# Pair attention with wide maxima, its first rows made one stage earlier, and a five-product second projection

## The diff under test

- Slot tiles: the 176 hidden units are 128 and a tail of 48. The tail is now written twice, into columns 0 to 47 and 64 to 111 of the second transposed block. After the transpose, rows 0 to 63 of the 16-bit block keep the high half and rows 64 to 127 are replaced by the low half. The down weights have the tail's rows twice as well. The tail then needs two products (by the weights' high and low halves), so a tile has five products instead of six. VectorE runs two operations in place of one in `expert_hidden`, and two in `expert_lo`.
- Maxima: two heads' scores now fill 1024 columns over two banks, and one reduction handles them. A step has two reductions instead of four. The exponentials' scores have two banks instead of three. Transposed maxima, transposed numerators and transposed outputs share one bank, with waits between them.
- `keep_busy` issues sixteen matmuls once per step ahead of the first half of `products`, into that half's own bank, instead of six after each half.
- First rows: tiles 0 and 1 are normalised for block b in the last round of block a, and stored to DRAM there.

```diff
+            for p in range(2):
+                sp.wait_ge(xhat_ok, GT * GROUPS + p + 1)
+                sp.dma_start(y_dram[p].rearrange("r s q -> s r q"), xhat[:, p, :]).then_inc(y_out, 16)
+            sp.wait_ge(y_out, 32)
...
-                if not last:
-                    used = (xhat_ok, GT * i + GT)
-                    ln_rstd(nc, pool, mv, rstd, half[:, :], ln_mv, GT * i + 2 * GT, ln_add, i + 2, ln_rs, SETUP, waits=[used])
+                used = (xhat_ok, GT * i + GT)
+                ln_rstd(nc, pool, mv, rstd, half[:, :], ln_mv, GT * i + 2 * GT, ln_add, i + 2, ln_rs, SETUP, scale=S_Y if last else 1.0, waits=[used])
...
+                if last:
+                    dve.wait_ge(x_new, GT)
+                ln_statistics(nc, dve, tiles(0 if last else i + 1), mv, stats, ln_st, ln_mv, i + 1, SETUP)
                 pT_lo(HKV - 1)
-                if not last:
-                    dve.wait_ge(xtr, 2 * i + 2)
+                dve.wait_ge(xtr, 2 * i + 2)
+                if last:
+                    dve.wait_ge(ln_rs, i + 2)
+                    for j in range(2):
+                        ln_normalise(nc, dve, tiles(0)[j], xhat[:, j, :], mv, rstd, j, xhat_ok)
+                else:
                     normalise(i + 1)
...
-        B = [ctx.enter_context(nc.psum_tensor(f"b_bank{n}", [P, 512], F32)) for n in range(8)]
+        M = [ctx.enter_context(nc.psum_tensor(f"b_max{n}", [P, 4, Q], F32)) for n in range(2)]
+        S = [ctx.enter_context(nc.psum_tensor(f"b_sc{n}", [P, 512], F32)) for n in range(2)]
+        O = ctx.enter_context(nc.psum_tensor("b_out", [P, 512], F32))
+        R = ctx.enter_context(nc.psum_tensor("b_tr", [P, 512], F32))
...
-            store_y(0, 0, 0)
             sp.wait_ge(zeroed, 1)
             stack_y(0, 0)
-            store_y(1, 1, 0)
             load_values(0, 0)
             load_values(1, 1)
             stack_y(1, 1)
...
-            rstd_of(0)
-            rstd_of(1)
-            nc.gpsimd.memset(y32[:, :, :], 0.0).then_inc(zeroed, 1)
...
             def reduce_max(s, t, k):
-                dve.wait_ge(m_mm, 4 * s + k + 1)
+                dve.wait_ge(m_mm, 2 * s + k + 1)
                 if k == 0 and not (isinstance(s, int) and s < 4):
                     dve.wait_ge(m_tr, s - 3)
-                nc.vector.tensor_reduce(out=mx[:, t % 4, k::XJ].unsqueeze(2), in_=B[k % 2][:, :].rearrange("p (t l) -> p t l", t=2),
-                                        axis=AX.X, op=ALU.max).then_inc(m_red, 1)
+                nc.vector.tensor_reduce(out=mx[:, t % 4, 4 * k:4 * k + 4].unsqueeze(2), in_=M[k][:, :, :], axis=AX.X, op=ALU.max).then_inc(m_red, 1)
...
-            for p in range(3):
-                statistics(p)
-                normalise(p, p % 2)
+                nc.vector.scalar_tensor_tensor(xtile(p), R[:, 0:D], gamma[:, 0:1], xtile(p), ALU.mult, ALU.add).then_inc(x_new, 1)
+
+            statistics(2)
+            normalise(2, 0)
             for s in range(AHEAD):
-                for k in range(XJ):
+                for k in range(2):
...
-            def keep_busy():
-                for c in range(2):
-                    for j in range(1, XJ):
-                        nc.tensor.matmul(B[2][32 * j:32 * j + 32, c * Q:(c + 1) * Q], fill[:, 32 * j:32 * j + 32], fill[:, :], start=True, stop=True)
+            def keep_busy(h):
+                for _ in range(4):
+                    for j in range(XJ):
+                        nc.tensor.matmul(O[32 * j:32 * j + 32, h * Q:(h + 1) * Q], fill[:, 32 * j:32 * j + 32], fill[:, :], start=True, stop=True)
 
             def maxima_bank(i, t, k):
-                r, g = t // 2 % RING, 4 * (UN * i + t) + k
+                g = 2 * (UN * i + t) + k
                 if k == 0 and t % 2 == 0:
                     pe.wait_ge(y_cv, 4 * i + t // 2 + 1)
                     pe.wait_ge(k_cv, 4 * i + t // 2 + 1)
@@ -1035,9 +1034,11 @@
                     pe.wait_ge(m_red, g - 1)
 
             def maxima_scores(t, k, q):
-                r, h, rows = t // 2 % RING, t % 2, head_rows(k)
-                ins = nc.tensor.matmul(B[k % 2][:, q * Q:(q + 1) * Q], yst[rows, r, h, q * P:(q + 1) * P],
-                                       kst[rows, r, h * Q:(h + 1) * Q], start=True, stop=True)
+                r, h = t // 2 % RING, t % 2
+                for j in (2 * k, 2 * k + 1):
+                    rows = head_rows(j)
+                    ins = nc.tensor.matmul(M[k][:, 2 * (j % 2) + q, :], yst[rows, r, h, q * P:(q + 1) * P],
+                                           kst[rows, r, h * Q:(h + 1) * Q], start=True, stop=True)
                 if q == 1:
                     ins.then_inc(m_mm, 1)
 
...
-                ago = AGO[t % 2][k]
-                if not (isinstance(g, int) and g < ago):
-                    pe.wait_ge(e_exp, g - ago + 1)
+                if not (isinstance(g, int) and g < 2):
+                    pe.wait_ge(e_exp, g - 1)
...
-                ins = nc.tensor.matmul(B[3 + TURN[t % 2][k]][:, l * Q:(l + 1) * Q], kst[rows, r, h * Q + l * P:h * Q + (l + 1) * P],
+                ins = nc.tensor.matmul(S[k % 2][:, l * Q:(l + 1) * Q], kst[rows, r, h * Q + l * P:h * Q + (l + 1) * P],
...
+                if l == 0:
+                    keep_busy(h)
...
-                        if more:
-                            maxima_bank(i, t + AHEAD, k)
+                        maxima = more and k % 2 == 0
+                        if maxima:
+                            maxima_bank(i, t + AHEAD, k // 2)
                         scores_bank(s, t, k)
                         for half in range(2):
-                            if more:
-                                maxima_scores(t + AHEAD, k, half)
+                            if maxima:
+                                maxima_scores(t + AHEAD, k // 2, half)
                             scores(t, k, half)
                         if k == 1 and max_comes(t, first, last):
                             pe.wait_ge(m_row, s - 1 + AHEAD)
+                            if t % 2 == 0 and not (first and t < 4):
+                                pe.wait_ge(r_ok, 4 * i + (t - 4) // 2 + 1)
+                            if t % 4 == 3 and not (first and t < 7):
+                                pe.wait_ge(x_new, 2 * i + (t - 7) // 4 + 1)
                             transpose_max(s - 1 + AHEAD, (t - 1 + AHEAD) % UN)
-                        if k % 2 == 1 and not (first and t == 0):
-                            products(i if t else i - 1, (t - 1) % UN, k // 2)
-                            keep_busy()
-                        if k == 2 and (divides or outputs):
+                        if k == 3 and (divides or outputs):
+                            pe.wait_ge(m_row, s + AHEAD if max_comes(t, first, last) else SEQS * XS)
                             if divides:
                                 if t % 4 == 1:
                                     pe.wait_ge(r_ok, 4 * i + (t - 3) // 2)
@@ -1129,6 +1134,8 @@
                                 transpose_numerators(4 * i + (t - 3) // 2, ((t - 3) // 2) % 2)
                             else:
                                 transpose_output(2 * i + (t - 6) // 4)
+                        if k % 2 == 1 and not (first and t == 0):
+                            products(i if t else i - 1, (t - 1) % UN, k // 2)
...
-        eTl = sb("etlo", [P, 2, 2, P], F16)
+        eTl = sb("etlo", [P, 2, P], F16)
+        TAIL = I_MOE - P
...
-                nc.vector.scalar_tensor_tensor(eh[:, i % 2, 0:I_MOE], egs[:, i % 2], scale, B[i % 2][:, I_MOE:2 * I_MOE], ALU.mult, ALU.mult).then_inc(e_hs, 1)
+                nc.vector.scalar_tensor_tensor(eh[:, i % 2, 0:I_MOE], egs[:, i % 2], scale, B[i % 2][:, I_MOE:2 * I_MOE], ALU.mult, ALU.mult)
+                nc.vector.scalar_tensor_tensor(eh[:, i % 2, P + 64:P + 64 + TAIL], egs[:, i % 2, P:I_MOE], scale, B[i % 2][:, I_MOE + P:2 * I_MOE],
+                                               ALU.mult, ALU.mult).then_inc(e_hs, 1)
...
-                nc.vector.tensor_tensor(eTl[:, i % 2].rearrange("p k n -> p (k n)"), B[2 + i % 2][:, 0:2 * P],
-                                        eTh[:, i % 2].rearrange("p k n -> p (k n)"), ALU.subtract).then_inc(e_lo, 1)
+                nc.vector.tensor_tensor(eTl[:, i % 2], B[2 + i % 2][:, 0:P], eTh[:, i % 2, 0], ALU.subtract)
+                both = eTh[64:P, i % 2, 1]
+                nc.vector.tensor_tensor(both, B[2 + i % 2][64:P, P:2 * P], both, ALU.subtract).then_inc(e_lo, 1)
...
+                out = B[4 + i % 2][:, 0:D]
+                matmul3(nc, out, (eTh[:, i % 2, 0], eTl[:, i % 2]), expert_cols(expert[i % 3], ED_OFF, 2 * D, 0, D), True, False)
+                tail = expert_cols(expert[i % 3], ED_OFF, 2 * D, D, D)
+                nc.tensor.matmul(out, eTh[:, i % 2, 1], tail[0], start=False, stop=False)
+                nc.tensor.matmul(out, eTh[:, i % 2, 1], tail[1], start=False, stop=True).then_inc(e_dn, 1)
...
+        if n == 2:
+            padded[..., P + 64:I_MOE + 64, :] = w[..., P:, :]
```

(55 more changed lines are left out.)

17 lines of the change are left out of this document (5 added, 12 removed).

## The program it belongs to

```python
x = x + gqa_attention(layernorm(x), Wq, Wk, Wv, Wo)          # block a: 16 heads, 4 key heads, head size 128
x = x + gamma * cross(layernorm(x), ctx, ctx)                # block b
x = x + moe(layernorm(x))                                    # block c

def cross(q, k, v):        # per sequence: (64, 256); 8 heads of 8 rows each, softmax over 256 columns
    qk = einsum('bhdq,bhdl->bhql', qh, kh) / sqrt(8)         # 256 x 256 scores per head
    return einsum('bhql,bhdl->bhdq', softmax(qk), vh)

def moe(h):                # 8 experts, the two best of each row, plus a shared expert of 704 units
    gate, up = split(h @ gate_up[e].T)                       # 176 units each
    out += (silu(gate) * up @ down[e].T) * combine[:, e]     # the "second projection" is @ down[e].T
```

## The kernel as it stood

| what | us |
|---|---|
| time, median of 3 runs (1662.73 to 1671.38) | 1668.56 |
| the profiled execution's own time | 1652.45 |
| its span | 1650.5 |
| busy TensorE matmul / VectorE / ScalarE / GpSimd | 1502.6 / 1141.1 / 858.4 / 839.2 |
| L968, the maxima reductions: 512 of them, mean 688 ns | 338.5 |
| L938, the exponentials: 512 of them, mean 596 ns | 294.4 |
| L1027, the matmuls that nobody reads: 1524 of them, mean 275 ns | 101.3 |
| TensorE matmul busy from 700 to 710 / 710 to 730 / 730 to 750 / 750 to 770 | 9.65 / 19.69 / 0.00 / 12.74 |
| granted TensorE clock, 735 to 770 / 870 to 1000 | 0.50 / 1.00 |

### One profiled run, no edit

One profiled execution on the slowest core, in us unless ns is written; L12 is line 12 of the kernel. 1 busy time (PEld: TensorE's weight loads), 2 busy tenths in 40 slices (PEclk: granted clock), 3 DMA queues, 4 the chain that ended last, 5 costly groups with the idle time before them and its releaser, 6 DMA issues. The chain is left out here.

```text
span 1650.5 us, 41775 instructions
## 1 busy us (share of the span) xinstructions
PE 1502.6 (91%) x14015; PEld 883.7 (54%) x14015; DVE 1141.1 (69%) x2463; ACT 858.4 (52%) x1733; POOL 839.2 (51%) x950
## 2 busy tenths in 40 slices
PE   6999999999999999966999999999996997999998
PEld 3575757575666657552434444444443554666655
DVE  6757475756656575726888888888877985666643
ACT  4444434352534344433777777777774441555532
POOL 2342524251524334257677777777744675343463
PEclk9999999999999999986999999999998999999999
DMA  8662100000000000002333333333400122443287
GB/s 331 297 298 111 56 15 0 0 0 0 0 0 0 0 0 0 1 31 77 99 105 83 96 105 97 89 102 93 108 23 13 61 82 90 122 118 109 80 151 167
DMA packets 57957, 132.45 MB, mean 80 GB/s; under 512 B 7823, under 2 KB 42511, under 8 KB 57071
## 3 DMA queue, kind: packets, MB, share of 16 engines
q1 hardware_dynamic: 41914, 104.65, 19.7%
q0 software_dynamic: 14928, 26.36, 6.3%
q10 hardware_dynamic: 1024, 0.26, 0.1%
HBM read 104.64 MB, written 62.16 MB: 101 GB/s over the span
## 5 line engine op out<-in xcount | busy, mean ns | idle before, releaser
L968 DVE TENSOR_REDUCE b_mx<-b_bank 128x2 f32<-128x512 f32 x512 | 338.5, 688 | 70.3 <-PE b_bank L1039 66.2
L938 ACT ACTIVATE b_pr<-b_bank 128x512 f32<-128x512 f32 x512 | 294.4, 596 | 111.6 <-PE b_bank L1054 106.6
L232 POOL TENSOR_TENSOR a_pr<-a_pr,a_sm 128x512 f32<-128x512 f32 x64 | 65.4, 1044 | 323.9 <-DVE a_sm L440 323.9
L1039 PE MATMUL b_bank<-b_kst,b_yst 32*128 32x256 f16 x1024 | 170.9, 278 | 57.3 <-POOL b_yst L841 21.4
L416 DVE TENSOR_TENSOR a_qcs<-a_bank,a_tabq 128x512 f32<-128x512 f32 x256 | 162.5, 681 | 86.0 <-PE a_bank L107 85.9
L1054 PE MATMUL b_bank<-b_yst,b_kst 32*128 32x256 f16 x1024 | 170.1, 276 | 0.0
L1068 PE MATMUL b_bank<-b_pr,b_vst 128*32 128x256 f32 x2048 | 165.2, 395 | 0.3 <-ACT b_num L924 0.3
L238 POOL TENSOR_TENSOR a_at<-a_a,a_at 128x512 f16<-128x512 f32 x128 | 146.6, 1167 | 35.4 <-ACT a_at L327 35.4
L105 PE MATMUL a_bank<-a_wh,a_at 128*128 128x256 f16 x512 | 140.1, 274 | 0.0
L106 PE MATMUL a_bank<-a_wl,a_at 128*128 128x256 f16 x512 | 139.6, 273 | 0.0
L107 PE MATMUL a_bank<-a_wh,a_at 128*128 128x256 f16 x512 | 139.6, 273 | 0.0
(11 more groups left out here) (207 smaller groups left out, 3704.2 us busy)
## 6 DMA issues: line engine op xcount, KB each, us to landing
z_slots<-in_pad SPq DMA_DIRECT2D x7, 4356.0 KB
b_c<-in_ctxS SPq DMA_DIRECT2D x32, 512.0 KB, 6.7
b_y<-y_rows SPq DMA_DIRECT2D x128, 96.0 KB
c_z<-z_slots SPq DMA_DIRECT2D x71, 132.0 KB
x_res<-y_parts POOLq DMA_DIRECT2D x16, 512.0 KB, 6.4
b_wst<-in_wC SPq DMA_DIRECT2D x14, 512.0 KB, 7.4
a_at<-in_wA SPq DMA_DIRECT2D x10, 512.0 KB, 7.1
z_slots<-in_pad SPq DMA_DIRECT2D x1, 4488.0 KB
```

The costliest lines, as they stand in the source:

```text
L938: nc.scalar.activation(pr[:, 4 * (t % 2) + ORDER[k], :], B[3 + TURN[t % 2][k]][:, :], ACT.Exp, scale=1.0 / (S_Y * S_C * float(np.sqrt(XD)) ...
L968: nc.vector.tensor_reduce(out=mx[:, t % 4, k::XJ].unsqueeze(2), in_=B[k % 2][:, :].rearrange("p (t l) -> p t l", t=2), axis=AX.X, op=ALU.m ...
L1039: ins = nc.tensor.matmul(B[k % 2][:, q * Q:(q + 1) * Q], yst[rows, r, h, q * P:(q + 1) * P], kst[rows, r, h * Q:(h + 1) * Q], start=True, ...
```

## Measured

The edit saved 0.95% of the run time.

The changed kernel took 1648.93 us, median of 7 runs (1644.73 to 1656.73), and the kernel before 1667.7 us in 7 runs of its own. The ratio is 0.9905 with a 95% interval of 0.9876 to 0.9935. The range of the prediction (1620 to 1672) held the time.

The account below looks back on a forecast made before the run. The prediction took TensorE as the bound of block b's steady steps, though it waits for others. Start 10, steps 12 and slot tiles 1 make 23 us off 1668.56: 1646 us predicted, range 1620 to 1672.

Parts of the forecast that it names:

- The start of block b: Wait for the first stacked rows and the prologue reductions after it: 8 us and 2 us off, together 10 us.
- TensorE's wait for the first rows: At the start of block b, 21.4 us of waiting for GpSimd's first stacked rows: 8 us off.
- the prologue's reductions: Three reductions after the first rows, about 4 us a step at the low clock: wide operations save 2 us.
- The steps of block b: Some 125 steady steps of 3.84 us: fewer waits of TensorE, less new ones, net 2.5 us per 100, 12 us.
- new waits: Block b's steps: two score banks and one shared transpose bank add perhaps 0.4 us every second step, 5 us per 100.
- so most of the 7.9 us should go, net 2.5 us per 100: Block b's steps: waits for the maxima, 4.1 + 3.8 us per 100, mostly vanish; after new waits, 12 us gained.
- The slot tiles: One product of six goes, 0.11 us times 71 or 7.8 us if TensorE alone bounds; net gain 1 us.
- the loop over VectorE: Slot tiles: ScalarE's high half, VectorE's 425 ns low half, next projection; the low half becomes two operations, 0.1 us more.

Follow-up runs that it names:

- the steps changed alone: Kernel before with only block b's 1024-column reductions, two score banks, shared transpose bank and sixteen unread matmuls once a step: 1661.09 us beside 1667.79 us, ratio 0.9951.

## Review

### Why the prediction was right in sum, and wrong in two of its three terms

**The main cause.** The kernel got 15.6 to 18.8 us faster (1668.52 to 1652.88 us on one chip, 1667.7 to 1648.93 us in the first measurement) because of the 1024-column maxima reductions in block b, and secondly because block b starts earlier. With everything as changed but each wide reduction split into two of 512 columns, the kernel took 1666.27 us, against 1652.88 us with the reductions whole: 13.4 us of the gain hang on them. The earlier first rows alone took 1663.04 us against 1667.79 us. The five-product slot tiles took something back: without them the changed kernel took 1643.69 us.

**The start of block b: right, and a little less than forecast.** I took 8 us off TensorE's wait for the first rows, and 2 us for the prologue's reductions. Measured from block a's end to the first reduction the gap went from 21.3 to 14.5 us, 6.8 us, and from there to the first exponential from 12.3 to 11.3 us, 1.0 us: 7.8 us for a forecast of 10. The last output of block a ended at 731.1 instead of 730.1 us, but over all ten profiles that end lies between 729.7 and 731.9 us with and without the moved work, so no cost of it shows.

**The steps of block b: the mechanism wrong, the size near by luck.** I forecast 12 us, from waits of TensorE for the narrow reductions that would go (7.9 us per 100), less 5 us per 100 for new waits. With the steps changed alone the kernel gained 6.7 us by the medians (1661.09 against 1667.79 us), 1.0 us of it before the first exponential. In the whole change the totals leave about 13 us for the steps: 15.6 us in all, less 7.8 us for the start, plus about 5 us that the slot tiles lose. So the steps' gain lies between about 6 and 13 us, with 12 us in that range, but it didn't come the way I said.

What failed is the step "so most of the 7.9 us should go, net 2.5 us per 100". It has three faults. First, the 7.9 us are 4.1 us of matmuls and 3.8 us of weight loads, which are partly one wait seen in two queues, as at 1023 us of the profile before:

```profile
1023.26 0.09 PEld L1039 LDWEIGHTS b_bank<-b_kst,b_yst 32*128 32x128 f16 x1 [0.80 <-DVE b_mx L968]
...
1023.26 0.28 PE L1039 MATMUL b_bank<-b_kst,b_yst 32*128 32x256 f16 x1 [0.53 <-DVE b_mx L968]
```

TensorE's matmuls stood still for reductions for 4.1 us, not 7.9. Second, the waits didn't fall, they rose. From 775 to 1200 us the matmuls waited 17.0 us for reductions and 12.4 us for the DMA that inserts the maxima before. With the whole change, measured again, it was 9.9 us for reductions, 26.3 us for that DMA, 9.0 us for the divisions and 6.7 us for the exponentials. The divisions and the two score banks I had named, the growth of the wait for the DMA I had not. Third, I put the change in TensorE's own work at nothing, since sixteen unread matmuls in four column groups need four rounds as twelve in three did. In the same 425 us its matmuls were busy 392.74 us before and 365.40 us in the changed kernel; the unread ones, in one burst of sixteen instead of two of six, went from 90.2 to 70.4 us of it.

The longer waits and the smaller work cancel. At the full clock a step takes as long as before: 3.72 to 3.75 us in three traces with the old steps, 3.71 to 3.77 us in four with the new ones. (The forecast had 3.84 us, 480 us over 125 steps; the profile of before has 475.0 us over 127, stretches at the half clock included.) What is lower is the time at the half clock of 1.2 GHz. In profiles of kernels with the old steps, the stretches at that level between 775 and 1230 us sum to 6.8, 30.7 and 23.9 us, with the new steps to 10.2, 3.4, 17.0 and 3.4 us. These ranges overlap, so the timed runs carry more weight: their mean granted clock rose from 0.9705 (29 runs of before) to 0.9740 with the steps changed alone, and to 0.9787 and 0.9774 with the whole change, where the kernel before had 0.9716 beside the second. The earlier first rows alone account for 0.0013 of this (0.9718).

How much time that is can be estimated from the runs of the kernel before: fitted over them, a mean clock lower by 0.01 goes with 14 us more (29 runs) or 17 us more (the 18 on the other chip). By that, the clock makes 5 to 6 of the 6.7 us that the steps alone gained, and 8 to 10 of the 15.6 us of the whole, the earlier start's share included. Splitting the wide reductions took the clock from 0.9774 to 0.9741, worth about 5 of its 13.4 us; the rest is the slower step at the full clock, 3.82 against 3.72 us. So the wide reductions gave in two ways: they made up at the full clock for the new waits of the arrangement, and the clock was higher with them.

In the profile of before, the one fall of the clock inside the steps came at about 856 us. The timeline of TensorE there (start, duration, then in brackets the idle time before it and its releaser):

```profile
854.02 0.28 PE L1039 MATMUL b_bank<-b_kst,b_yst 32*128 32x256 f16 x1 [1.00 <-DVE b_mx L968]
...
854.62 0.28 PE L1039 MATMUL b_bank<-b_kst,b_yst 32*128 32x256 f16 x1 [0.20 <-DVE b_mx L968]
...
856.50 0.39 PE L1039 MATMUL b_bank<-b_kst,b_yst 32*128 32x256 f16 x1 [0.38 <-DVE b_mx L968]
```

Three idle pieces within 3 us, all for VectorE's narrow reductions, and at the third the matmul takes 0.39 instead of 0.28 us. The nine falls in the two other profiles with the old steps look alike: just before each stand idle pieces of 1.3 to 2.5 us together, every one ended by a narrow reduction, the longest 1.90 us. With the new steps seven of the ten falls in four profiles stand behind waits for the wide reductions, none of which is over 1.27 us; of the other three, one stands behind a wait for the DMA of the maxima (2.29 us), one behind waits for the exponentials and a reduction, and one behind an idle piece for which the profile gives no cause. So wide reductions shorten such pieces and don't end them. That the shorter pieces are why the clock was higher is my reading; no run takes it apart from the other waits. In the Trainium skill, "TensorE: Matmul & The Clock Gate", section "A second HAM failure mode: psum-queue depth-cycling", short idle times between groups of matmuls make the clock swing between its two levels. The trace agrees in kind: the idle pieces before the fall are 1.00, 0.20 and 0.38 us.

With the new banks and order but narrow reductions, a step at the full clock takes 3.82 us, and the kernel is back at the time of before (ratio 0.9994). No run has wide reductions without the new banks, since each needs two of them. A 512-column reduction takes 692 ns and a 1024-column one 1223 ns (medians), so two narrow ones cost 161 ns more, 0.32 us a step, where I had estimated 0.2. The Trainium skill, "VectorE: DVE Perf Modes", section "The TRN2 errata — SBUF-src ops pay a fixed extra latency per instruction", gives a VectorE operation from PSUM to SBUF 120 cycles plus one per element at 0.96 GHz, from which I estimate a fixed part of 125 ns. This trace has 161 ns, and the measurement decides.

**The slot tiles: wrong.** I forecast a net gain of 1 us: 7.8 us from a product less, most of it lost again on the loop over VectorE. The stretch of 71 tiles went from 163.5 to 168.0 us, and to 168.8 us with this part alone; 1676.93 us against 1667.79 us for the kernel with it alone, and 1652.88 against 1643.69 us with and without it in the changed kernel (the intervals of those two ratios, 0.9881 to 0.9944 and 0.9825 to 0.9893, just touch). The term that was mis-sized is VectorE's. I had counted 0.1 us for the split of `expert_lo` and nothing for the second operation in `expert_hidden`. Measured, the first is two operations of 290 and 294 ns in place of one of 425 ns, and the second adds 196 ns, 0.355 us a tile in busy time. From 1420 to 1560 us VectorE was busy 112.14 us instead of 92.85 us. The second operation in `expert_hidden` is the one that TensorE meets: it is the last to read the bank that the next projection writes, and from 1380 to 1540 us TensorE's idle time there went from 5.6 us for the single operation to 12.6 us. A tile takes 2.34 us on average before (163.5 over 70) and 2.40 us after, and the loss is greatest where VectorE also has the seven small operations of `destinations`: one tile in five takes 2.54 us, the others 2.31 to 2.42 us, where before all took 2.32 to 2.35 us. TensorE does work less, 121.70 against 130.40 us in the same 140 us, and the time it saves it waits. The longer stretch explains about 5 us of the 9 us between the medians; part of the rest goes with the clock (0.9774 with this part, 0.9792 without it), and what remains isn't explained.

**The sum.** The forecast was 23 us, and 15.6 to 18.8 us came. The start gave 2 us less than forecast, the slot tiles about 6 us less, and the steps gave what they gave by a mechanism that the forecast didn't have, so that the total came near is partly luck.

**What stays open.** First rows alone and steps alone give 0.9969 and 0.9951, in product 0.9920. The two together without the slot part gave 0.9859 (0.9825 to 0.9893), which is 10 us better. The ends of the parts' intervals, multiplied, go from 0.9871 to 0.9968 and so overlap it. The fixed stretches don't show it: the gap to the first reduction was 14.7 us in the kernel with both and 14.5 us with the first rows alone. They were measured on two chips, and the mean granted clock was 0.9792 with both and 0.9740 with the steps alone. Whether the two parts help each other or the chips and runs scatter wasn't settled. Putting sixteen unread matmuls in one place of the old steps, instead of twelve in two, cost 39.5 us by itself (1707.26 against 1667.79 us). By the same estimate 15 to 18 us of this go with the clock (0.9597 against 0.9705); a step at the full clock took 3.84 instead of 3.72 us, and the matmuls' waits for the narrow reductions from 775 to 1225 us went from 17.0 to 29.5 us. Number, place and bank changed together there, and no run takes them apart, nor does one leave the unread matmuls of before in the new steps. So what the burst of sixteen gave or cost within the changed kernel is open; with eight in it the kernel took 1647.1 us, against 1652.88 us with sixteen, and those intervals overlap.

### What to carry to other kernels

Where TensorE bounds a loop but stops now and then for another engine's small operations, merging those can pay in the pace and in the granted clock, and new waits of the rearrangement can eat the first; so compare the granted clock of many executions, and the pace at the full clock, before you explain a time. Don't add a weight load's wait to a matmul's: they can be one wait, and only the matmul's is time lost. Count every operation that a saved matmul adds elsewhere at its own measured time, 0.2 us for even 48 columns, and look at the tiles where that engine has extra work. Don't take the sign of a 1% change from one profile of each kernel: here the two spans went the wrong way.

### What the runs showed that I had not expected

- Executions of one kernel on one chip differ by 18 us (1659.39 to 1677.49 us in 29 runs of the kernel before), with a mean granted clock from 0.965 to 0.976; the profiled execution of before happened to have almost no low time in its steps.
- Unread matmuls don't act by their number. Twelve in two places of the old steps went with a low time of 7 to 31 us, sixteen in one place with 75 us; and of the sixteen in the new steps, eight could go: the clock fell from 0.9774 to 0.9685, yet the time was 1647.1 us, not above 1652.88 us.
- The new banks, order and unread matmuls, with narrow reductions in them, gave a higher mean clock than before (0.9741) and a slower step at the full clock (3.82 us), and with the earlier first rows in it the kernel still took 1666.27 us.
